# Block attention beside a top-k search: who writes which PSUM bank, and a slot product cut into pieces

### What is the reference?

```python
# block attention: 8 heads of 32, blocks of 64 rows
scores = einsum('bnqhd,bnkhd->bhnqk', q, k) * dk ** -0.5
out = einsum('bhnqk,bnkhd->bnqhd', softmax(scores), v)
x = x + out @ Wo + bo
# expert choice: every expert takes its `capacity` = 512 best rows
top_vals, token_idx = top_k((x_flat @ Wg.T).T, capacity)
token_w = softmax(top_vals)
xg = x_flat[token_idx]                       # gathered, through two matrices, scattered back
```

### Which lines change?

1. **Banks.** The Wo product goes into the right half of bank 2, beside the transposed output in the left half. Bank 3 is left to counts, ranks, sums and slots. The waits of a count for the copies of `y1_sb` and `oT_sb` are gone; the output transpose now waits for `y1_sb` instead.
2. **Order.** TensorE transposes the output behind the product with V, no longer ahead of it. ScalarE computes the exponential ahead of the copy of the transposed output.
3. **Small jobs inside the steps.** The three small jobs become `extra`, between Wo product and V product of steps 17, 18 and 19; the `copied` waits and `free_banks` are gone. The token weights are computed in VectorE's step 19, between its own work.
4. **One-hots by tile.** `hot1` starts at step 19 and builds, per step, everything for 4 of the 32 tile columns: 4 `tensor_tensor` of 128 elements for `lo` and 4 of 256 for `hi`, all in bf16. Multiplying by the partition number is now GpSimd's (4 `tensor_scalar` a step), by the tile number ScalarE's (4 `activation` a step).
5. **Slot product by steps.** 8 matmuls in each of steps 21 to 28 accumulate in bank 3; the indices are written in step 28.
6. **Four output buffers** `e_y`; the copy of tile `t` waits for the store of tile `t-4`.
7. The weights of expert 1 and the gather of expert 0 are issued one tile earlier (`NT - 5`), and all loops of this stage are written out.

```diff
-                    for c in range(DC):
-                        last = pe.matmul(bank[3][:, 0:D], e_oT[:, b.par, c, :], wo1_s[:, c, :],
+                    for c in range(DC):
+                        last = pe.matmul(bank[2][:, D:2 * D], e_oT[:, b.par, c, :], wo1_s[:, c, :],
                                          start=c == 0, stop=c == DC - 1)
                     last.then_inc(y1_ps, 1)
                 if search:
-                    if s.at_least(3):
-                        pe.wait_ge(y1_sb, s.t - 2)
                     count(s, 0, 3)
...
+                if extra is not None:
+                    extra()
...
+            def add_slots(i):
+
+                pe.wait_ge(wts_r, 1)
+                pe.wait_ge(ones_r, 2 * i + 2)
+                pe.wait_ge(pid_r, i + 1)
+                pe.wait_ge(tile_f, i + 1)
+                for c in range(HT * i, HT * i + HT):
+                    for q in range(2):
+                        last = pe.matmul(bank[3][:, D + q * P:D + (q + 1) * P], hot1_hi[:, c, q * P:(q + 1) * P],
+                                         hot1_lo[:, c, :, q * 4:(q + 1) * 4, :],
+                                         start=c == 0 and q == 0, stop=c == NT - 1 and q == 1)
...
-                        act.wait_ge(fin_out[b.par], 16 * b.half)
-                    act.activation(e_y[:, b.par, :], bank[3][:, 0:D], ACT.Copy).then_inc(y1_sb, 1)
+                    if b.at_least(4):
+                        act.wait_ge(fin_out[b.t % 4], 16 * (b.t // 4))
+                    act.activation(e_y[:, b.t % 4, :], bank[2][:, D:2 * D], ACT.Copy).then_inc(y1_sb, 1)
...
+                if i >= 2:
+                    dve.wait_ge(pid_r, i - 1)
+                    dve.wait_ge(tile_f, i - 1)
+                for k in range(HT):
+                    c = HT * i + k
+                    last = dve.tensor_tensor(lo_raw[:, i % 2, k, :, :], iota16,
+                                             lo_d[:, :, c:c + 1].broadcast_to([P, E, 16]), ALU.is_equal)
+                last.then_inc(ones_r, 1)
+                for k in range(HT):
+                    c = HT * i + k
+                    last = dve.tensor_tensor(hot1_hi[:, c, :].rearrange("p (e k) -> p e k", e=E), iota32,
+                                             hi_d[:, :, c:c + 1].broadcast_to([P, E, 32]), ALU.is_equal)
+                last.then_inc(ones_r, 1)
...
+            def times_partition(i):
+
+                pool.wait_ge(ones_r, 2 * i + 1)
+                for k in range(HT):
+                    last = pool.tensor_scalar(hot1_lo[:, HT * i + k, 0, :, :], lo_raw[:, i % 2, k, :, :], pid0[:, :], 1.0,
+                                              ALU.mult, ALU.mult)
+                last.then_inc(pid_r, 1)
```

More of the change, by code:

```diff
@@ new lines, in step_e, with chosen_before, ranks_T @@
+                if search:
+                    count(s, 1, 3)
+            def chosen_before():
+                pe.wait_ge(rank1, 3)
+                pe.matmul(bank[3][:, 0:2], earlier[:, :], s_tot, start=True, stop=True)
+                pe.matmul(bank[3][:, 2:4], same_e[:, :], s_tot, start=True, stop=True).then_inc(rank1, 1)
+            def ranks_T():
+                pe.wait_ge(rank1, 6)
+                for h in range(2):
+                    last = pe.transpose(bank[3][:, D + h * P:D + (h + 1) * P], s_in[0][:, h * P:(h + 1) * P], ident[:, :])
+                last.then_inc(rank1, 1)
@@ new lines, in sum_exp @@
+            def sum_exp():
+                pe.wait_ge(rank1, 9)
+                pe.matmul(bank[3][:, 0:E], onesf, s_zp, start=True, stop=True).then_inc(rank1, 1)
+            def add_slots(i):
[8 more added lines that the diff above has]
+                                         start=c == 0 and q == 0, stop=c == NT - 1 and q == 1)
+                if i == NT // HT - 1:
+                    last.then_inc(slots1, 1)
@@ L991, in _ @@
             for h in range(2):
                 last = pe.transpose(bank[3][:, D + h * P:D + (h + 1) * P], sc_by_h[:, h, :], ident[:, :])
-            last.then_inc(scT, 1)
-            for t in range(SR):
-                step_e(Step(t // 2, t % 2), search=True)
-            step_e(Step(SR // 2, 0))
-            pe.wait_ge(rank1, 1)
-            free_banks(SR)
-            pe.matmul(bank[1][:, 2 * D - 4:2 * D - 2], earlier[:, :], s_tot, start=True, stop=True)
-            pe.matmul(bank[1][:, 2 * D - 2:2 * D], same_e[:, :], s_tot, start=True, stop=True).then_inc(rank1, 1)
@@ L1002, in _ @@
-            step_e(Step(SR // 2, 1), copied=(rank1, 3))
-            pe.wait_ge(rank1, 4)
-            free_banks(SR + 1)
-            for h in range(2):
-                last = pe.transpose(bank[3][:, D + h * P:D + (h + 1) * P], s_in[0][:, h * P:(h + 1) * P], ident[:, :])
-            last.then_inc(rank1, 1)
-            step_e(Step(SR // 2 + 1, 0), copied=(rank1, 6))
-            pe.wait_ge(zsum, 1)
-            free_banks(SR + 2)
-            pe.matmul(bank[1][:, 2 * D - E:2 * D], onesf, s_zp, start=True, stop=True).then_inc(zsum, 1)
@@ L1027, in _ @@
[L1027 to L1029 removed]
+            last.then_inc(rank1, 1)
+            for t in range(SR + 1):
+                step_e(Step(t // 2, t % 2), search=t < SR)
+            step_e(Step(SR // 2, 1), extra=chosen_before)
+            step_e(Step(SR // 2 + 1, 0), extra=ranks_T)
+            step_e(Step(SR // 2 + 1, 1), extra=sum_exp)
+            step_e(Step(SR // 2 + 2, 0))
```

212 lines of the change are left out of this document (92 added, 120 removed).

### What did one profiled run look like?

How to read it: one execution, slowest core, us unless ns; L and a number is a source line. 1 busy time by engine, 2 the same in 40 slices (tenths; PEclk the granted TensorE clock), 3 DMA queues, 4 the chain that set the end, 5 groups by cost and what they waited for, 6 DMA issues and landing times.

```text
span 855.2 us, 20300 instructions
## 1 busy us (share of the span) xinstructions
PE 784.3 (92%) x6524; PEld 695.0 (81%) x6524; DVE 582.7 (68%) x1423; ACT 378.3 (44%) x880; POOL 421.0 (49%) x522
## 2 busy tenths in 40 slices
PE   6999999999999999999799997887778968999993
PEld 5888748999999999999799996665655757988883
DVE  5888784666666666775777776888695546667751
ACT  5445344444444444443355453444332345345530
POOL 4767780444454434794888871111111341666335
PEclk9999999999999999999999998999887779999997
DMA  8778331343433333543676662443363263666324
GB/s 278 236 248 289 132 109 56 111 123 115 128 107 118 115 109 123 153 139 100 201 199 199 199 173 54 95 97 86 67 162 67 57 205 121 181 138 138 69 26 49
DMA packets 140475, 114.90 MB, mean 134 GB/s; under 512 B 49762, under 2 KB 130658, under 8 KB 140388
## 3 DMA queue, kind: packets, MB, share of 16 engines
q1 hardware_dynamic: 127524, 87.94, 34.5%
q0 software_dynamic: 12288, 25.31, 12.7%
q10 hardware_dynamic: 576, 0.52, 0.2%
HBM read 68.77 MB, written 40.76 MB: 128 GB/s over the span
## 4 chain that ended last, share of the span: by engine, by line
PE 81%; DVE 6%; issue 5%; DMA 2%; POOL 2%; ACT 2%; SPq 1%; DVEq 0%; POOLq 0%; ACTq 0%
PE bank L829 15%; PE banks L847 12%; PE bank L1056 10%; PE bank L887 7%; PE banks L1072 4%; PE banks L703 4%; PE bank L710 3%; PE banks L768 3%; PE banks L757 2%; PE bank L951 2%; PE bank L1023 2%; PE bank L816 2%; PE bank L896 2%; DMA out_x<-rw 2%; PE banks L896 2%
## 5 line engine op out<-in xcount | busy, mean ns | idle before, releaser
L829 PE MATMUL bank<-rw,rt 128*128 128x128 f32 x1136 | 138.6, 275 | 0.9 <-ACT rw L1159 0.6
L829 PEld LDWEIGHTS bank<-rw,rt 128*128 128x128 f32 x1136 | 132.5, 192 | 1.8 <-issue 1.3
L847 PE MATMUL banks<-r_split,rt_split 128*128 x852 | 118.7, 289 | 0.1
L1946 POOL TENSOR_TENSOR rw<-r,rw 128x128 f32<-128x128 f32 x64 | 42.9, 670 | 134.2 <-DMA rw<-in_sin_q 134.2
L847 PEld LDWEIGHTS banks<-r_split,rt_split 128*128 128x128 f32 x852 | 106.1, 190 | 0.3 <-issue 0.3
L1056 PE MATMUL bank<-r_split 128*128 128x512 f32 x384 | 92.0, 400 | 8.1 <-DVE r_split L1811 4.9
L1056 PEld LDWEIGHTS bank<-r_split 128*128 128x128 f32 x384 | 73.9, 194 | 24.1 <-issue 8.7
L1576 DVE TENSOR_TENSOR rt_split<-rw,rt_split 128x512 fp32r<-128x512 f32 x71 | 54.1, 762 | 49.4 <-ACT rt_split L1210 49.4
L2002 POOL TENSOR_TENSOR rw<-rw 128x256 f32<-128x256 f32 x32 | 23.3, 731 | 129.1 <-ACT rw L1268 129.1
L1934 POOL DMA_INDIRECT rows_by_expert<-rw,slots x64 | 66.3, 1035 | 34.1 <-DVE slots L1467 17.7
L1570 DVE TENSOR_TENSOR rw<-rw 128x512 f32<-128x512 f32 x71 | 54.2, 764 | 41.4 <-ACT rw L1204 41.2
(11 more groups left out here) (252 smaller groups left out, 1656.8 us busy)
## 6 DMA issues: line engine op xcount, KB each, us to landing
rw<-rows_by_expert SPq DMA_DIRECT2D x71, 128.0 KB, 2.1
results_by_slot<-rw SPq DMA_DIRECT2D x71, 128.0 KB, 2.1
r<-in_w SPq DMA_DIRECT2D x16, 512.0 KB, 4.5
rt<-in_w SPq DMA_DIRECT2D x8, 1024.0 KB, 6.1
rw<-in_x SPq DMA_DIRECT2D x16, 256.0 KB, 3.0
rw<-in_sin_q SPq DMA_DIRECT2D x32, 128.0 KB, 2.5
rw<-x_layer SPq DMA_DIRECT2D x32, 128.0 KB, 2.2
rows_layer<-rw SPq DMA_DIRECT2D x32, 128.0 KB
```

The costliest lines, as they stand in the source:

```text
L829: last = pe.matmul(bank[1 + t % 2][:, k * P:(k + 1) * P], c_w1[:, t % 2, c, k * P:(k + 1) * P], c_xT[:, t % 2, c, :], start=c == 0, stop=c ...
L847: last = pe.matmul(bank[6 + t % 2][:, 0:D], h[:, t % XB, c, :], w[:, ds(e2, 1), o + c * D:o + (c + 1) * D], start=n == 0, stop=n == 3 * HC ...
```

### How fast was the old version?

| | |
|---|---|
| time, median of 3 runs | 856.53 us (855.87 to 858.45) |
| profiled execution | 856.97 us, span of the trace 855.2 us |
| block attention, first score matmul to the last stage's first matmul | 520.2 to 694.2 us |
| search steps 3 to 15 | 532.7 to 586.5 us |
| slot product | 653.0 to 668.2 us |
| share busy over the whole span | PE 92%, DVE 68%, ACT 44%, POOL 49% |

### Did it help?

Faster: a run takes 3.7% less time than it did.

The changed kernel takes 825.44 us (median of 8 runs, 823.34 to 827.84) against 857.58 us (8 runs, 855.87 to 860.51): a ratio of 0.9627, 95% interval 0.9606 to 0.9648. Forecast were 828 us, in a range of 820 to 842. Its profiled execution took 828.29 us with a span of 826.4, so 28.8 us less span than before; that execution is slower than each of the eight.

The account below looks back on a forecast made before the run. Search was taken as bound by a loop through TensorE and VectorE, one-hot steps by VectorE. From the profiled 856.97 us, -5.1 - 6.1 + 1.5 - 14.3 - 4.6 = -28.6 gave 828.4, stated as 828 us; range 820 to 842.

Parts of the forecast that it names:

- Search, -5.1: Search steps: count's 0.56 us wait for ScalarE goes, VectorE's 3.73 decides, 4.14 becomes 3.75 us over 13 steps: -5.1 us.
- Tile 16 to 19, -6.1: Steps 16 to 18: 5.2 us of VectorE idle time goes, token weights (0.9) move behind tile 19: -6.1 us.
- Tile 19 to 28, +1.5: One-hot steps: eight at 4.95 us, including 0.85 of collisions with GpSimd, plus weights and one 4.0 us step: +1.5 us.
- the 0.5 us that was named as a sign of being wrong: One-hot steps: GpSimd multiplications over 0.5 us would show the prediction wrong; the nearest form took 0.343.
- Tile 28 to 30, -14.3: Slots and indices: with the 15.19 us block cut into steps, 24.33 us becomes 10.0: -14.3 us.
- End, -4.6: Last output copy: four output buffers remove its 4.56 us wait for a store: -4.6 us.
- Full exclusion (837): One-hot steps: VectorE and GpSimd exclude each other in full, 6.0 us a step, 837 us; chance 0.11.
- GpSimd as the bound (862): One-hot steps: GpSimd becomes the bound, kernel slower than before; 862 us at 2.1 us a multiplication; chance 0.03.
- the lower clock in steps 21 to 28 (852): Steps 21 to 28: TensorE at its lower clock needs 7.9 us a step, 852 us; chance 0.05.
- The search loop that "keeps its 4.14" (833): Search steps: stay at 4.14 us because VectorE's own subtraction held the verdict, 833 us; chance 0.12.
- No output copy waits for a store (833): Denied rival, the end: last output copy waits again, stores queued behind expert 1's weights, 833 us; chance 0.10.
- Two bf16 values at a time (821): One-hot steps: VectorE takes two bf16 values at once, TensorE's 4.1 us decides, 821 us; chance 0.04.

Follow-up runs that it names:

- 3: Changed kernel, GpSimd's residual add moved beside VectorE's subtraction in all steps, `times_partition` one tile earlier; 825.63 us, 0.9654.
- 11: Changed kernel, GpSimd's residual add moved beside VectorE's subtraction in the search steps alone; 822.15 us, 0.9601.
- 12: Kernel before, only with this stage's loops on ScalarE, VectorE and GpSimd written out; 855.87 us, 0.9986.
- 2: Changed kernel with the old order inside a step: output transpose ahead of the V product, exponential last; 826.45 us, 0.9659.
- 6: Kernel before with the change of banks alone, the output transpose waiting for ScalarE's copy of the Wo product; 864.90 us, 1.0091.
- 1: Changed kernel with two output buffers again instead of four; 830.61 us, 0.9694.
- 10: Changed kernel with two of ScalarE's four multiplications a step given to GpSimd, which then does six; 827.26 us, 0.9646.
- 4: Changed kernel with the slot product in one block again, in step 28, one-hots as changed; 826.84 us, 0.9660.
- 7: Changed kernel with the slot product in one block and the one-hots laid out in memory as before; 864.17 us, 1.0075.
- 9: Changed kernel with two output buffers, and expert 1's weights and expert 0's gather one tile later, as before; 835.21 us, 0.9735.
- 5: Changed kernel run again unchanged, which gave the second profile of it; 825.53 us, 0.9629.

### Why the prediction came out, step by step

The total was right, and the sum under it was not: in the first profile two of the five terms are within 1 us, one gained 8.0 us more than forecast, two gained 3.0 and 4.3 less. That they cancel to 0.1 us there is luck; the second profile gained 3.5 us more than the sum.

*Search, -5.1; measured -2.1 and -3.2.* "The 0.56 us goes" is right, "VectorE decides" too. Three things failed. The 3.73 was taken from a pass in which GpSimd added nothing yet; its add costs the loop 0.15 us a step (3.875 against 3.725 and 3.71, experiments 3 and 11). In the first profile tile 3 to 4 took 5.32 us at a mean clock of 0.68, 1.4 more than a steady step. And the gain is hardly the bank's. Between the kernels the step goes 4.16, 3.95 (loops written out, 12), 3.91 (new banks and buffers, old order, 2), 3.875 (order): 0.20 of the 0.28 us came from an edit that I had costed at nothing. The bank alone, with loops, gave 0.08 (6). The changed kernel with loops was not run. That moving the transpose "costs nothing here" holds only in sum. It takes 0.20 us a step away (3.91 in experiment 2, 3.71 in 11, threshold updates undisturbed in both) and puts GpSimd's add on the update, which gives back most of that. Left where it was, the transpose has a new wait of 0.65 us in the old kernel's later steps, and that is part of why banks alone were a loss.

*Tile 16 to 19, -6.1; -6.5.* Right in mechanism and size: VectorE waits nowhere in it, and TensorE has its full clock there.

*Tile 19 to 28, +1.5; -6.5 and -6.1.* The step was mis-sized, 4.95 against 4.14 us. The instructions were nearly right (0.89 and 1.52 us, forecast 0.8 and 1.36); the collision was not: 0.10 us a step in place of 0.85. I had taken its price from a GpSimd instruction with two inputs and given it to one with a single input. The two-input residual add does take 0.4 to 0.7 us from VectorE in this stage as well (1.33 against 0.89, 2.14 against 1.42, the latter with a multiplication beside it too). The single-input multiplications do collide, but GpSimd pays: the two beside the comparisons take 0.75 us each in place of 0.36. That is over the 0.5 us that was named as a sign of being wrong, and it cost nothing because GpSimd had time to spare, 21.44 us busy of 32.30 in these steps. Whether the second input, the type or the size makes the difference, no run here separates. Besides, the step after the one-hots took 2.08 us and not 4.0, because TensorE had run ahead. Four buffers are in this term, not in the last: without them it is 4.1 us more (1).

The Trainium skill, SBUF — State Buffer, section "Who interferes with whom", has VectorE's two-SBUF-input instruction and a GpSimd instruction that reads SBUF exclude each other. The runs agree that such pairs disturb each other, and show a very uneven split: two multiplications take 1.49 us in place of 0.72 beside a group of comparisons, and the group takes 1.52 in place of 1.42; in experiment 10 it takes 1.51. The add, with two inputs, holds a threshold update of 0.22 us until its own end, 565.88, where the update ends at 565.89.

*Tile 28 to 30, -14.3; -13.3 and -14.2.* Right number, wrong cause. The prediction explained the gain by cutting the block and spreading it over steps. The same block uncut takes 3.74 us (4), and with the old layout 15.29 (7): the order of the one-hots in memory made the difference, and the cut adds 1 to 3 us. The price itself, 0.237 us a matmul worked out from the earlier trace rows, should have been asked for its cause. It was put down to the half clock, and half of it taken for the full clock (1.0 us for eight). But with the old layout it is 0.24 at either level (7), and with the new one eight take 0.61.

The Trainium skill, Advanced Engine Details and Errata, section "SBUF Cachelines", states lines of 16 bytes and full rate only where following accesses hit the same line. Operands 64 bytes apart never do. The runs agree: 0.239 us a matmul so (15.29 / 64), 0.058 side by side (3.74 / 64).

*End, -4.6; -0.3 and -2.0.* The wait is gone, as said. The prediction had this from the four buffers, but 3 us of it go already with the earlier weights (1 and 9: 4.16 against 1.15 us). From tile 31 to the last stage the changed kernel takes 14.19 us, 12.71 in experiments 4, 5 and 11, 16.89 before: the gain of 4.2 is there when the clock holds. The step that failed is that nothing else changes: TensorE idles 2.81 us during the index writing and then fell to half clock in both profiles of this kernel, tile 30 to 31 taking 4.74 and 4.47 us where experiment 11 took 3.37. Even that is 1.0 more than the 2.33 before, and why is open.

*Rivals.* Full exclusion (837), GpSimd as the bound (862) and the lower clock in steps 21 to 28 (852) did not come: a one-hot step is 4.14 us and the clock 1.00 from 604.7 to 637.0. The search loop that "keeps its 4.14" (833) did not either, though experiment 6 shows how near it was: with the bank alone it keeps 4.08. No output copy waits for a store (833). Two bf16 values at a time (821) did not come either: a comparison of 256 elements in a row of four takes 0.36 us and one of 128 takes 0.22, about 1 ns for each further element.

### What carries over to other kernels?

When a group of matmuls costs several times what its columns would, look at the spacing of its operands in memory before its place in the program; side by side was worth more here than any rescheduling. Where a wait in a loop is removed, ask which instruction behind it takes the wait over, and price it in the steps where that engine is the one waited for, too: the bank alone lost 8 us. Take "what this engine needs by itself" from a pass in which its neighbours already do all their work. And when a slow stretch also shows a low clock, look for a piece of it at the full clock before halving its price.

### What did the runs show of the hardware?

- 64 matmuls of 128 columns in bf16: 3.74 us with operands side by side at clock 1.00; 15.29 us with elements 64 bytes apart, at 0.61. The latter start about 0.24 us apart at clock 1.00 and at 0.50, and the clock fell among them although TensorE had no idle time.
- Writes with that spacing, the three engines beside each other in both cases: 1.18 us in place of 0.38 for VectorE's 256 elements, 0.62 in place of 0.22 for ScalarE's 128, 1.18 in place of 0.55 for GpSimd's 128. The price of one engine alone is not shown.
- GpSimd multiplications with one input cost four VectorE comparisons 0.10 us in 1.42, and took 0.75 us each themselves in place of 0.36; one two-input add of 0.73 us cost them 0.4 to 0.7, and a threshold update of 0.22 us another 0.16.
- Loops on three engines cost 0.20 us of a 4.16 us step in which TensorE waits for ScalarE.
- After the same wait of 2.81 us TensorE's V product took 1.61 us in the changed kernel's profile and 0.94 in experiment 11's: the length of the wait alone does not say whether the clock falls.
